# Two pairs of batches per turn of the attention loop

## What was changed

The loop takes two pairs in each turn, seven turns in place of fourteen. The body holds the eight units twice, for the pairs `turn * 2 + 1` and `turn * 2 + 2`. The class that counts the uses of PSUM banks is adapted to it: its counts advance by two pairs per turn. No operation on data is added, dropped or put elsewhere in the order.

```diff
+TURN = 2
 class Uses:
     def at(self, use):
-        if self.pair is not None:
-            return use + (self.pair - 1) * self.per_pair
+        if self.turn is not None:
+            return use + self.turn * (TURN * self.per_pair)
         if self.loop_end is not None and use <= self.loop_end:
-            return use + self.per_pair * (self.pairs - 3)
+            return use + self.per_pair * (self.pairs - 2 - TURN)
         return use
...
     def leave_loop(self):
-        assert self.count - self.entered == self.per_pair
+        assert self.count - self.entered == TURN * self.per_pair
         self.loop_end = self.count
-        self.count += self.per_pair * (self.pairs - 3)
+        self.count += self.per_pair * (self.pairs - 2 - TURN)
...
-            with eng.Fori(1, PAIRS - 1) as pair:
+            with eng.Fori(0, (PAIRS - 2) // TURN) as turn:
                 for u in uses:
-                    u.enter_loop(pair)
-                for l in range(UNITS):
-                    steps(Span("loop", pair, True, True, True), l)
+                    u.enter_loop(turn)
+                for i in range(TURN):
+                    for l in range(UNITS):
+                        steps(Span("loop", turn * TURN + (i + 1), True, True, True), l)
```

More of the change, by code:

```diff
@@ L14 @@
 X, XY = mybir.AxisListType.X, mybir.AxisListType.XY
+TURN = 2
 class Uses:
     def __init__(self, per_pair, pairs):
-        self.per_pair, self.pairs, self.count, self.pair = per_pair, pairs, 0, None
+        self.per_pair, self.pairs, self.count, self.turn = per_pair, pairs, 0, None
         self.loop_end = None
@@ L29, in at, with enter_loop @@
     def at(self, use):
-        if self.pair is not None:
-            return use + (self.pair - 1) * self.per_pair
+        if self.turn is not None:
+            return use + self.turn * (TURN * self.per_pair)
         if self.loop_end is not None and use <= self.loop_end:
-            return use + self.per_pair * (self.pairs - 3)
+            return use + self.per_pair * (self.pairs - 2 - TURN)
         return use
-    def enter_loop(self, pair):
-        self.pair, self.entered = pair, self.count
+    def enter_loop(self, turn):
+        self.turn, self.entered = turn, self.count
     def leave_loop(self):
-        assert self.count - self.entered == self.per_pair
+        assert self.count - self.entered == TURN * self.per_pair
         self.loop_end = self.count
-        self.count += self.per_pair * (self.pairs - 3)
-        self.pair = None
+        self.count += self.per_pair * (self.pairs - 2 - TURN)
+        self.turn = None
 def wait_for(eng, sem, value):
```

## What the kernel has to compute

```python
def reference(x, ctx, ...):          # x 32x100x512, ctx 32x361x256, all float32
    # attention: 16 heads of 128
    q = rmsnorm((layernorm(x) @ Wq).reshape(B, Sq, 16, 128), gq)
    k = rmsnorm((ctx @ Wk).reshape(B, Skv, 16, 128), gk)
    v = (ctx @ Wv).reshape(B, Skv, 16, 128)
    attn = softmax(einsum('bqhd,bkhd->bhqk', q, k) / sqrt(128))
    x = x + tanh(g_xattn) * (einsum('bhqk,bkhd->bqhd', attn, v).reshape(B, Sq, 2048) @ Wo)
    # experts: top 4 of 32 by logits, inner width 256
    t = layernorm(x)
    w, e = top_k(t @ gate_w.T + gate_b, 4); w = softmax(w)
    glu = silu-like product of (t @ w_gate[e]) and (t @ w_up[e])   # clipped, alpha 1.702
    return x + tanh(g_ffn) * sum over the four of w * (glu @ w_down[e] + b_down[e])
```

## The kernel as it stood

| what | value |
|---|---|
| median of 3 runs | 3711.59 us (3710.74 to 3715.36) |
| the profiled execution: its time, its span | 3715.66 us, 3713.7 us |
| PE busy | 3430.0 us (92%), 21016 matmuls |
| DVE, ACT, POOL busy | 1868.6, 1588.2, 1434.4 us |
| PE's share of the chain that ended last | 81% |
| mean granted clock of PE | 0.975 |

### One profiled run, no edit

The page is one execution under the profiler, slowest core; times in us unless marked ns, Lnnn a source line. Parts: engine busy times, 40 slices in busy tenths (PEclk is TensorE's granted clock), DMA queues, the critical chain, the costliest instruction groups (busy, mean ns, idle before and its releaser), DMA issues.

```text
span 3713.7 us, 65201 instructions
## 1 busy us (share of the span) xinstructions
PE 3430.0 (92%) x21016; PEld 2131.5 (57%) x21017; DVE 1868.6 (50%) x3576; ACT 1588.2 (43%) x3366; POOL 1434.4 (39%) x1336
## 2 busy tenths in 40 slices
PE   2799999999999999999999999999479999999998
PEld 1466666666666666666666666676244444444443
DVE  4656565565655656565565655656582222222222
ACT  2455455554545545555454555555103222222222
POOL 1234334343443434334343343433314444444444
PEclk9799999999999999999999999999779999999999
DMA  4000000000000000000100010000024565665441
GB/s 153 14 21 13 18 15 25 18 17 18 13 18 26 14 20 13 18 22 17 22 13 18 13 26 18 17 13 12 25 70 101 117 162 139 168 153 121 77 73 30
DMA packets 115716, 172.91 MB, mean 47 GB/s; under 512 B 18065, under 2 KB 66815, under 8 KB 115507
## 3 DMA queue, kind: packets, MB, share of 16 engines
q1 hardware_dynamic: 79203, 93.41, 9.3%
q0 software_dynamic: 30000, 63.66, 9.3%
q10 hardware_dynamic: 6304, 12.58, 0.9%
HBM read 129.61 MB, written 48.35 MB: 48 GB/s over the span
## 4 chain that ended last, share of the span: by engine, by line
PE 81%; DVE 6%; issue 3%; DMA 3%; POOL 2%; ACT 1%; SPq 0%; POOLq 0%; DVEq 0%; ACTq 0%
PE ps_k L1402 13%; PE ps_s L1597 11%; PE ps_a L1346 11%; PE ps_a L1454 9%; PE ps_w L1432 8%; PE ps_a L1371 7%; PE ps_s L1446 7%; PE ps_a L1545 4%; PE ps_k L1619 3%; PE ps_w L1619 3%; PE ps_a L1498 2%; PE ps_w L1566 2%; DMA out<-o_tile,scatter_now 1%; POOL rk L673 1%; PE ps_s L1595 1%
## 5 line engine op out<-in xcount | busy, mean ns | idle before, releaser
L660 POOL TENSOR_TENSOR probs<-probs,p_inv 100x722 f32<-100x722 f32 x256 | 355.0, 1389 | 785.8 <-DVE p_inv L1097 785.8
L1402 PE MATMUL ps_k<-wk_sb,ctxT 128*128 128x512 f16 x2304 | 597.1, 387 | 0.0
L854 ACT ACTIVATE probs<-ps_s,s_bias,rq 100x361 f32<-100x361 f32 x512 | 332.5, 652 | 393.5 <-DVE s_bias L1090 392.6
L1597 PE MATMUL ps_s<-w_ring,xT_tile 128*128 x1056 | 491.6, 608 | 0.0
L1454 PE MATMUL ps_a<-pT,ctx 128*128 128x400 f16 (+1 forms) x2304 | 412.2, 332 | 37.7 <-DVE ctxT L1016 37.7
L1432 PE MATMUL ps_w<-wo_sb,oT 128*100 128x512 f16 x1536 | 376.2, 381 | 1.2 <-DVE oT L1107 1.2
L1101 DVE SCALAR_TENSOR_TENSOR pT<-ps_a,pT 128x400 f16<-128x400 f32 (+1 forms) x384 | 207.4, 568 | 335.4 <-ACT pT L864 335.4
L751 POOL DMA_INDIRECT out<-o_tile,scatter_now x132 | 211.1, 1599 | 409.7 <-issue 274.6
L1446 PE MATMUL ps_s<-kT,qT 128*100 128x361 f32 x1024 | 356.9, 470 | 3.4 <-ACT probs L854 3.4
L670 POOL TENSOR_SCALAR k_se<-k_ss,epsk 128x12 f32<-128x12 f32 x128 | 41.1, 321 | 814.2 <-DVE k_ss L1131 695.7
L1306 DVE TENSOR_SCALAR g_min<-ps_s 128x256 f32<-128x256 f32 x132 | 56.0, 424 | 592.8 <-PE ps_s L1597 592.8
(11 more groups left out here) (212 smaller groups left out, 5213.1 us busy)
## 6 DMA issues: line engine op xcount, KB each, us to landing
w_ring<-in_L_ffn_w_gate SPq DMA_DIRECT2D x32, 512.0 KB, 4.5
w_ring<-in_L_ffn_w_up SPq DMA_DIRECT2D x32, 512.0 KB, 5.6
w_ring<-in_L_ffn_w_down SPq DMA_DIRECT2D x32, 512.0 KB, 6.6
ctx_whole<-in_ctx SPq DMA_DIRECT2D x32, 256.0 KB, 2.8
x_in<-in_x SPq DMA_DIRECT2D x32, 200.0 KB
x1xn<-in_x SPq DMA_DIRECT2D x32, 200.0 KB
out<-x1xn SPq DMA_DIRECT2D x32, 200.0 KB
xn_rows<-x1xn SPq DMA_DIRECT2D x32, 200.0 KB
```

What stands on the lines that cost most here:

```text
L660: pool.tensor_tensor(pr, pr, p_inv[:, parity, 2 * hp:2 * hp + 2].unsqueeze(2) .broadcast_to([SQ, 2, SK]), ALU.mult).then_inc(probs_ready, 1)
L854: act.activation(probs[:, (l - lag) % 2, h, :], ps_s[0:SQ, j, 0:SK], ACT.Exp, bias=s_bias[:, hp, j:j + 1], scale=rq[:, g, h, r:r + 1], acc ...
L1402: last = mm(ps_k[:, t, :], ctxT16[:, slot, CC * xp + c, 128 * t:128 * t + 128], wk16[:, l % NG, c, W_HALF[wp], :], start=(c == 0 and (xp, ...
L1597: last = mm(ps_gu[:, r, :], xT_tile[:, r, c, :], wr[:, ds(w + c * 2 * F, 2 * F)], start=False, stop=(c == MC - 1))
```

## Forecast, written ahead of the run

TensorE was taken to set the time in the loop. Seven jumps fewer, at up to 4.7 us each (33 us), were trimmed to 31 us: 3711.6 - 31 = 3680.6 us, predicted as 3680 us, range 3669 to 3696 us.

## Measured

Run time went down by 0.96%.

| | before | after |
|---|---|---|
| median | 3713.6 us (3710.74 to 3718.63, 6 runs) | 3675.97 us (3672.47 to 3688.36, 6 runs) |
| ratio, with 95% interval | | 0.9904 (0.9888 to 0.992) |
| profiled execution: time, span | 3715.66, 3713.7 us | 3675.85, 3674.0 us |
| jumps back of TensorE that show a gap | 13 | 6 |
| mean granted clock of PE | 0.975 | 0.978 |

The kernel became 0.96% faster, by the interval between 0.8 and 1.1%, that is 30 to 42 us. In the file after, every line number stands four higher: L1402, L1432, L1346, L1545 are now L1406, L1436, L1350, L1549.

The account below looks back on a forecast made before the run.

Parts of the forecast that it names:

- TensorE sets the time in the loop: Inside the loop TensorE is busy nearly without a gap, and the other engines have slack.
- the gaps put down to issue at the seam of two turns: TensorE's 13 gaps of about 3.0 us, 39.3 us in all, where one turn meets the next, read as the jump itself.
- instructions that have to be fetched again: At each jump back, the sequencer has to get the instructions at the loop's head again; gap about 3.0 us.
- Idle time: TensorE's gaps at the 7 jumps taken away: 7 x 3.0 = 21 us saved.
- The whole price: Idle time plus slower matmuls, up to 4.7 us per jump: 7 x 4.7 = 33 us, of which 31 us was taken off.
- The slower matmuls behind a jump: After the gap, nine L1402 matmuls took 3.45 us against 2.11 us in straight code; the jump's price beyond 2.9 us idle.
- No new wait: At the seam now inside a turn, keys and context are there in time, so no new wait was expected.
- The way to the slower side: Doubled body fetched worse: 6 jumps each stall 10 us more, small gaps inside; 60 us lost, about 3740 us; slower 0.05.

## Afterwards

### Why the prediction was right

The time before the change was 3711.6 us. The prediction was 3680 us in a range of 3669 to 3696, and the median came at 3676.0.

**The main cause.** TensorE's own jump back to the head of its loop costs 4.57 us on average, and the change takes 7 of 13 jumps away. It was predicted that TensorE sets the time in the loop and that the gaps put down to issue at the seam of two turns are the jump's. With two pairs per turn on TensorE alone, the kernel took 0.9905 of the time before, as with the whole change (0.9904); with two pairs per turn on all the other engines and one on TensorE, it took 1.0 (0.999 to 1.0011). So all of the gain is TensorE's.

**Where the gap comes from.** The prediction read it as instructions that have to be fetched again. DMA queue q8 brings TensorE's instructions: its packets fell when TensorE's loop alone was changed and stayed when only the others' were. It carried 188 packets with 13 jumps, 168 with 6 and 157 with one, for the same matmuls, and the gaps fell with it: 39.3 us in 13, 18.3 in 6, 2.9 in one. The times fit too. At each of the 13 jumps before and the 6 after, a packet of q8 starts 0.1 to 0.7 us after TensorE falls idle. This is one of them in the kernel before, the queues in the 2.9 us of its gap, 870.2 to 873.1 us:

```profile
q1 hardware_dynamic: 126, 0.13, 16.5%
q8 instruction: 1, 0.02, 2.2%
```

In seven idle gaps of 8.4 to 8.5 us that 60 semaphore increments on TensorE made at seams without a jump, q8 brought nothing. So a fetch stands at each of these jumps and in none of those other gaps. No run took the fetch away from this loop and left its jump in place; the nearest to it is the loop of the experts, a far shorter one, where TensorE's gaps are 0.9 us at most and q8 moved one packet in 870 us (shown in the last section). The Trainium skill, in "Runtime: NRT & Kernel Launch", section "Instruction fetch mechanics", says that instructions are prefetched in sequence only and that a taken branch to a target outside the current two pages forces a fetch before execution goes on. By that rule each of these long jumps stalls and a seam in straight code need not, and the traces agree: 2.7 to 3.4 us at jumps, no gap at the seams that became straight code.

**The sum.** Idle time was put at 7 x 3.0 = 21 us; it fell by 39.3 - 18.3 = 21.0. The whole price was read from a single jump as 4.7 us, and then trimmed to 31 us for seven. Over all 13 jumps the trace gives 59.4 us, 4.57 each, and the loop became 32.3 us shorter. The interval of the timed runs, 30 to 42 us, holds both. One thing here was luck. The 4.7 us was called the most that a jump costs, but four of the 13 jumps cost 5.9 to 6.0 us, four 4.7 to 5.0 and five 3.1 to 3.5; that the one read lay near the mean could not be known from it. The medians lie 37.6 us apart, 5 us more than the loop gave; the rest of the span differs by as much between kernels in which it is the same (1498.0 to 1505.4 us).

**The slower matmuls behind a jump.** They were counted in, and rightly. They come and go: beyond the gap, 8 of 13 jumps before lost 1.6 to 3.2 us, and 5 lost 0.2. Over the 6 us behind the gap the granted clock was 0.50 at the worst, that is 1.2 GHz, 0.72 at others, and 1.00, 2.4 GHz, behind a jump that lost 0.2. An idle gap of 8.5 us with no jump at all lost 1.8 to 2.5 us in the same way, and behind a wait of 3.54 us for GpSimd, again without a jump, the granted clock was 0.72 over 6 us. So idle time suffices for it; why some gaps of 3 us at the jump cost clock and others not stays open. The Trainium skill, in "TensorE: Matmul & The Clock Gate", section "Part 1: The HAM clock gate", gives these two levels for an idle and a busy engine, and idle time as what lowers the clock; the 0.50 and the 1.00 agree.

**No new wait, and no worse fetch of a longer body.** The prediction took from the end of the loop, where straight code followed, that keys and context are there in time at a seam inside a turn. From the last matmuls of unit 7 to those of the next unit 0 it takes 20.98 us at such a seam, as it did at the loop's end, and TensorE's waits for VectorE's ctxT stay at 37.0 us. The way to the slower side, a body that is fetched worse, did not come: the gap was 3.0 us with one pair per turn, 3.1 with two, 2.9 with seven.

### What to carry to other kernels

Look in the waits of the busiest engine for gaps put down to issue whose count is the number of turns less one: if they stand at the jump and none stands where the same seam runs into straight code, and if that engine sets the time there, unrolling is worth the gap and the clock lost behind it, times the jumps taken away. Price it over all the jumps, not one, since the clock's part changes from jump to jump. With seven pairs per turn the kernel took 3658.97 us and its loop was another 21.2 us shorter, so most of the 27.0 us that were left of the price could still be had.

### What was not expected of the hardware

The doubled body cost VectorE gaps that it had not had. Queue q14, the second of the two that bring instructions, carried 21 packets with one pair per turn on all engines but TensorE and 104 or 105 with two, and with two VectorE waited at its jumps, which it had not done before. Its line in the waits after the change, 390 to 2500 us:

```profile
DVE oT L1111 <- issue: 15.1, 6, 2.8
```

VectorE has slack there, and with the other engines alone changed the time was the same to 0.1%.

A jump need not cost 3 us. The loop of the experts has 31 turns and a far shorter body, some 80 matmuls of TensorE in a turn against 1133 in the loop of the attention. TensorE waits at most of its jumps, but shortly, as its row in the kernel before shows, 2700 to 3714 us; from 2820 to 3690 us, q8 moved one packet:

```profile
PE ps_s L1595 <- issue: 10.3, 24, 0.9
```

```profile
q8 instruction: 1, 0.02, 0.0%
```

And 60 increments of a semaphore on TensorE's queue, meant to take 3 us, left it idle for 8.4 to 8.5 us, about 0.14 us each (8.5 / 60).
